# Other orders of the engines' steps in attention and in the recurrent layer, and the first output projection moved into the last attention unit

## The diff under test

Three things change. The lists of attention are cut at another place and partly reordered (units relabelled by one letter where the cut moved). The output projection of the first half, `project(0)`, no longer stands at the head of the middle part, behind attention's last waits, but hangs on the last value product (pv 11) of the last unit. The lists of the recurrent layer are cut at another place too, with some neighbouring steps swapped. What is computed stays the same.

```diff
--- before.py
+++ after.py
@@ -357,23 +357,23 @@
 
 ATT_ORDER = {
     "PE": """
-        E.st.28 E.pv.5 D.s1.17 E.st.29 E.st.30 E.st.31 D.s1.18 E.pv.6 E.st.32 E.st.33 D.s1.19 C.s1.0 E.st.34 E.st.35 E.pv.7 D.turn.1 E.st.36 E.st.37
-        E.pv.8 E.st.38 E.st.39 C.s1.1 D.st.0 D.st.1 C.s1.2 D.st.2 E.pv.9 D.st.3 C.s1.3 D.st.4 D.st.5 C.s1.4 E.pv.10 E.pv.11 D.st.6 C.s1.5 D.st.7
-        D.st.8 D.st.9 C.s1.6 D.pv.0 D.st.10 D.st.11 C.s1.7 D.st.12 C.s1.8 D.st.13 D.st.14 D.pv.1 C.turn.0 D.st.15 C.s1.9 D.st.16 D.st.17 C.s1.10
-        D.pv.2 D.st.18 D.st.19 C.s1.11 D.st.20 D.st.21 C.s1.12 D.pv.3 D.st.22 C.s1.13 D.st.23 D.st.24 D.st.25 C.s1.14 D.pv.4 C.s1.15 D.st.26 D.st.27
-        C.s1.16""",
+        D.s1.13 E.st.24 E.st.25 E.st.26 D.s1.14 E.pv.5 D.s1.15 E.st.27 E.st.28 E.st.29 D.s1.16 E.pv.6 E.st.30 D.s1.17 E.st.31 E.st.32 D.s1.18 E.pv.7
+        E.st.33 E.st.34 D.s1.19 E.st.35 E.pv.8 E.st.36 E.st.37 D.turn.1 C.s1.0 E.st.38 E.st.39 C.s1.1 D.st.0 D.st.1 C.s1.2 D.st.2 E.pv.9 C.s1.3
+        D.st.3 D.st.4 C.s1.4 E.pv.10 D.st.5 D.st.6 C.s1.5 E.pv.11 D.st.7 D.st.8 D.st.9 C.s1.6 D.pv.0 D.st.10 D.st.11 C.s1.7 D.st.12 C.s1.8 D.st.13
+        D.st.14 D.pv.1 D.st.15 C.s1.9 D.st.16 D.st.17 C.turn.0 D.pv.2 D.st.18 D.st.19 C.s1.10 D.pv.3 D.st.20 D.st.21 C.s1.11 C.s1.12 D.st.22 D.st.23
+        D.pv.4""",
     "ACT": """
-        E.st.22 E.o.0 E.st.23 E.st.24 E.st.25 E.st.26 E.st.27 E.st.28 E.st.29 E.st.30 E.st.31 E.st.32 E.st.33 E.st.34 E.st.35 E.st.36 E.st.37
-        E.st.38 E.st.39 D.st.0 D.st.1 D.st.2 D.st.3 D.st.4 D.st.5 D.st.6 E.o.1 D.st.7 D.st.8 D.st.9 D.st.10 D.st.11 D.st.12 D.st.13 D.st.14 D.st.15
-        D.st.16 D.st.17 D.st.18 D.st.19 D.st.20 D.st.21""",
+        E.o.0 E.st.21 E.st.22 E.st.23 E.st.24 E.st.25 E.st.26 E.st.27 E.st.28 E.st.29 E.st.30 E.st.31 E.st.32 E.st.33 E.st.34 E.st.35 E.st.36
+        E.st.37 E.st.38 E.st.39 D.st.0 D.st.1 D.st.2 D.st.3 D.st.4 D.st.5 D.st.6 E.o.1 D.st.7 D.st.8 D.st.9 D.st.10 D.st.11 D.st.12 D.st.13 D.st.14
+        D.st.15 D.st.16 D.st.17 D.st.18 D.st.19 D.st.20""",
     "DVE": """
-        B.s1.16 B.s1.17 B.s1.18 B.s1.19 B.nm A.s1.0 B.turn.1 A.s1.1 A.s1.2 A.s1.3 A.s1.4 A.s1.5 A.s1.6 A.s1.7 A.s1.8 A.turn.0 A.s1.9 A.s1.10 A.s1.11
-        A.s1.12 A.s1.13 A.s1.14 A.s1.15""",
+        B.s1.14 B.s1.15 B.s1.16 B.s1.17 B.s1.18 B.s1.19 B.nm B.turn.1 A.s1.0 A.s1.1 A.s1.2 A.s1.3 A.s1.4 A.s1.5 A.s1.6 A.s1.7 A.s1.8 A.s1.9 A.turn.0
+        A.s1.10 A.s1.11 A.s1.12 A.s1.13""",
     "POOL": """
-        D.hide.36 D.hide.37 D.hide.38 D.hide.39 C.hide.0 C.hide.1 C.hide.2 C.hide.3 C.hide.4 C.hide.5 C.hide.6 C.hide.7 C.hide.8 C.hide.9 B.cut.0
-        C.hide.10 C.hide.11 C.hide.28 C.hide.29 C.hide.30 B.v C.hide.31 C.hide.32 C.hide.33 B.cut.1 C.hide.34 C.hide.35""",
+        E.hide.9 E.hide.10 E.hide.11 D.cut.0 E.hide.28 E.hide.29 E.hide.30 E.hide.31 E.hide.32 E.hide.33 E.hide.34 E.hide.35 D.cut.1 E.hide.36
+        E.hide.37 E.hide.38 E.hide.39 D.hide.0 D.hide.1 D.hide.2 D.hide.3 D.hide.4 D.hide.5 C.v D.hide.6 D.hide.7 D.hide.8""",
     "SP": """
-        D.move B.qk B.rows.0 B.rows.1""",
+        D.qk D.rows.1 E.move C.rows.0""",
 }
 
 
@@ -889,7 +889,7 @@
     UP, DOWN, TURN_OUT, LOGITS = 2, (6, 0), 6, 2
     BEHIND = 3
     O_BANK = 0
-    AHEAD = (6, 34, 9)
+    AHEAD = (6, 34, 9, 11)
 
     DEN, SPREAD = (0, 4), (2, 6)
     den, HEADS = cst["den"], UNITS // KE * G
@@ -927,25 +927,26 @@
                              rec[:, n].rearrange("p c h -> p (c h)").unsqueeze(2).to_broadcast([P, TB * HEADS, D]), ACT.Copy).then_inc(widened, 1)
 
 
+    def project(pe, n):
+
+        if n == 0:
+            pe.wait_ge(ow.arrived, 32)
+        for k in range(KE):
+            pe.wait_ge(scaled, KE * n + k + 1)
+            for t in range(BT):
+                last = nc.tensor.matmul(ps[:, O_BANK + t // 2, (t % 2) * E:(t % 2 + 1) * E], yT[:, k, (n * BT + t) * P:(n * BT + t + 1) * P],
+                                        ow.wo[:, k, :], start=(k == 0 and t % 2 == 0), stop=(k == KE - 1), skip_group_check=True)
+        last.then_inc(projected, 1)
+
     ahead[("PE", "pv", AHEAD[0])] = lambda pe: turn_den(pe, 0)
     ahead[("ACT", "st", AHEAD[1])] = lambda act: widen(act, 0)
     ahead[("PE", "pv", AHEAD[2])] = lambda pe: spread_inverse(pe, 0)
+    ahead[("PE", "pv", AHEAD[3])] = lambda pe: project(pe, 0)
 
     def sync(sp):
         pass
 
     def tensor(pe):
-        def project(n):
-
-            if n == 0:
-                pe.wait_ge(ow.arrived, 32)
-            for k in range(KE):
-                pe.wait_ge(scaled, KE * n + k + 1)
-                for t in range(BT):
-                    last = nc.tensor.matmul(ps[:, O_BANK + t // 2, (t % 2) * E:(t % 2 + 1) * E], yT[:, k, (n * BT + t) * P:(n * BT + t + 1) * P],
-                                            ow.wo[:, k, :], start=(k == 0 and t % 2 == 0), stop=(k == KE - 1), skip_group_check=True)
-            last.then_inc(projected, 1)
-
         def turn(n):
 
             pe.wait_ge(o_norm.done, n + 1)
@@ -1006,7 +1007,6 @@
                                                 start=(k == 0 and i == 0), stop=(k == KE - 1 and i == 1))
             last.then_inc(uped, 1)
 
-        project(0)
         turn_den(pe, 1)
         keep_busy(nc, ps, ident, SPREAD[1], 16)
         turn(0)
@@ -1015,7 +1015,7 @@
             for c in range(NC):
                 up(n, c)
                 if n == 0 and c == 0:
-                    project(1)
+                    project(pe, 1)
                 if n + 1 < BLK and c == TURN:
                     turn(n + 1)
                 if n * NC + c >= BEHIND:
@@ -1290,19 +1290,19 @@
 
 ORDER = {
     "PE": """
-        L.pair.1 L.pair.2 O.w.1 E.proj.0.0.0 E.proj.0.0.1 X.ks.6 Y.o_turn O.s.1 S.k_turn.1 E.proj.0.1.0 X.w.6 E.proj.0.1.1 O.ks.2 S.y64 O.w.2 X.pw.6
-        X.s.6 O.s.2 S.z64 S.gate.0 O.ks.3 X.ks.7 S.gate.1 O.w.3 L.v_turn.0 X.w.7 S.y128 O.s.3 E.proj.1.1.0 E.proj.1.1.1 X.pw.7 O.ks.4 S.z128
-        L.k_turn.0 O.w.4 E.proj.2.0.0 O.s.4 L.v_turn.1 S.w.0 O.ks.5 E.proj.2.0.1 S.s.0 E.proj.2.1.0 O.w.5 E.proj.2.1.1 L.y32 S.ks.1 E.pair.0 Y.out
-        O.s.5 L.z32""",
+        O.w.1 E.proj.0.0.0 E.proj.0.0.1 X.ks.6 S.k_turn.1 O.s.1 Y.o_turn X.w.6 E.proj.0.1.0 O.ks.2 E.proj.0.1.1 S.y64 O.w.2 X.pw.6 X.s.6 O.s.2 S.z64
+        S.gate.0 O.ks.3 X.ks.7 S.gate.1 L.v_turn.0 O.w.3 X.w.7 S.y128 O.s.3 E.proj.1.1.0 E.proj.1.1.1 X.pw.7 O.ks.4 S.z128 L.k_turn.0 O.w.4
+        E.proj.2.0.0 O.s.4 L.v_turn.1 S.w.0 O.ks.5 E.proj.2.0.1 S.s.0 E.proj.2.1.0 E.proj.2.1.1 O.w.5 L.y32 S.ks.1 E.pair.0 Y.out O.s.5 L.z32
+        E.pair.1 E.pair.2""",
     "ACT": """
-        S.spread S.v_turn.1 L.tap.2.0 L.silu.0 X.w.5 L.tap.2.1 L.silu.1 S.y32 L.round Y.norm L.silu.2 O.w.1 L.blocks Y.o_turn E.tap.0.0 E.tap.0.1
-        X.w.6 S.y64 O.w.2 S.diag S.z64 O.w.3 X.w.7 X.pw.6 S.y128 E.tap.1.1 S.gate Y.og X.pw.7 L.v_turn.0 O.w.4 S.z128 X.round_wo S.w.0""",
+        L.round Y.norm S.v_turn.1 L.silu.2 O.w.1 L.blocks Y.o_turn X.w.6 X.round_wo E.tap.0.0 E.tap.0.1 S.y64 O.w.2 S.diag S.z64 O.w.3 S.gate X.pw.6
+        X.w.7 S.y128 E.tap.1.1 L.v_turn.0 Y.og O.w.4 S.z128 X.pw.7 S.w.0 L.spread E.silu.0 E.silu.1 E.tap.2.0 E.tap.2.1 O.w.5 L.y32""",
     "DVE": """
-        L.lanes Y.o_turn O.ks.2 S.k_turn.1 E.conv.0.0 X.s.6 O.s.2 E.conv.0.1 O.ks.3 X.ks.7 E.conv.0.2 O.s.3 X.pw.6 E.conv.1.0 O.ks.4 X.pw.7
-        E.conv.1.1 O.s.4 L.columns X.stats E.conv.1.2 O.ks.5 L.k_turn.0 L.turned S.s.0 E.decay E.conv.2.0 S.ks.1 E.conv.2.1 E.pair.0 E.conv.2.2
-        E.pair.1 O.s.5 E.pair.2 Y.out L.whole O.ks.6 S.s.1""",
+        L.lanes O.ks.2 Y.o_turn S.k_turn.1 E.conv.0.0 O.s.2 X.s.6 E.conv.0.1 O.ks.3 X.ks.7 E.conv.0.2 X.pw.6 O.s.3 O.ks.4 E.conv.1.0 E.conv.1.1
+        L.k_turn.0 O.s.4 X.pw.7 L.columns E.conv.1.2 X.stats O.ks.5 L.turned S.s.0 E.decay E.conv.2.0 S.ks.1 E.conv.2.1 E.pair.0 E.conv.2.2 E.pair.1
+        O.s.5 E.pair.2 Y.out L.whole O.ks.6 S.s.1""",
     "POOL": """
-        L.solve.2 L.solve.3 L.solve.4 E.scalars Y.og X.stats X.wo E.split L.qg E.solve.0 E.solve.1""",
+        L.solve.4 E.scalars Y.og X.stats E.split X.wo L.qg E.solve.0 E.solve.1 E.solve.2 E.solve.3""",
 }
```

## What the kernel has to compute

```python
def L0_attn(x, Wq, bq, Wk, bk, Wv, bv, Wo, bo):      # 32 query heads, 8 key/value heads, D = 8
    q, k, v = rope(x @ Wq + bq), rope(x @ Wk + bk), x @ Wv + bv
    att = softmax(where(causal, q @ k.T / sqrt(D), -inf))
    return (att @ v).reshape(b, t, E) @ Wo + bo
def L1_attn(x, ...):                                  # 16 heads, DK = DV = 128
    q, k, v = (silu(dwconv_causal(x @ W, conv_w, conv_b)) for W in (Wq, Wk, Wv))
    alpha, beta = sigmoid(x @ Wa + ba), sigmoid(x @ Wb + bb)
    # per token: err = S k - v;  S = alpha S - beta err k^T;  o = S q
    o = layernorm_per_head(o) * ln_w + ln_b
    return (o * sigmoid(x @ Wg)) @ Wo
x = layernorm(x + L0_attn(x)); x = layernorm(x + L0_ffn(x))
x = layernorm(x + L1_attn(x)); x = layernorm(x + L1_ffn(x))
```

## Baseline

| | |
|---|---|
| median of 3 runs | 824.71 us (824.02 to 827.47) |
| profiled execution, time | 828.24 us |
| its span on the slowest core | 826.5 us (other cores 809.0 to 820.2) |
| TensorE (PE) busy | 747.4 us, 90% |
| VectorE (DVE) busy | 601.9 us, 73% |
| ScalarE (ACT) busy | 531.0 us, 64% |
| GpSimd (POOL) busy | 416.0 us, 50% |
| mean granted TensorE clock | 0.959 |

### Profiler output for the unedited kernel

One profiled execution on the slowest core, in us unless ns is written; L12 is line 12 of the kernel. 1 busy time (PEld: TensorE's weight loads), 2 busy tenths in 40 slices (PEclk: granted clock), 3 DMA queues, 4 the chain that ended last, 5 costly groups with the idle time before them and its releaser, 6 DMA issues.

```text
span 826.5 us, 22294 instructions; the slowest of 8 cores (809.0 to 826.5 us)
## 1 busy us (share of the span) xinstructions
PE 747.4 (90%) x8803; PEld 540.5 (65%) x8803; DVE 601.9 (73%) x994; ACT 531.0 (64%) x1185; POOL 416.0 (50%) x978
## 2 busy tenths in 40 slices
PE   7998999999999999757689999999999999988975
PEld 3674333333324789646577888888888888877765
DVE  1787889988851656566578888888988888983335
ACT  1204888888887344334577788877888887875342
POOL 9033443445541134235545677667677766763122
PEclk9997999999999999987799999999999999997699
DMA  7262011110000000040211101222210222103000
GB/s 184 77 158 68 9 35 38 38 39 11 10 8 8 2 1 1 7 112 27 59 59 60 57 11 61 65 67 66 66 42 31 63 66 67 41 21 111 0 2 13
DMA packets 42712, 38.48 MB, mean 47 GB/s; under 512 B 9772, under 2 KB 36908, under 8 KB 42608
## 3 DMA queue, kind: packets, MB, share of 16 engines
q1 hardware_dynamic: 40972, 35.08, 15.2%
q10 hardware_dynamic: 1636, 1.97, 0.8%
HBM read 33.30 MB, written 2.36 MB: 43 GB/s over the span
## 4 chain that ended last, share of the span: by engine, by line
PE 24%; DVE 19%; POOL 5%; issue 5%; ACT 3%; DMA 2%; POOLq 0%; SPq 0%; DVEq 0%
DVE d_acc_kv L1932 8%; PE ps L1577 7%; DVE d_dec L1941 4%; PE ps L1709 3%; PE ps L1717 2%; PE ps L1696 2%; PE ps L1620 2%; DMA d_par<-in_dpar 2%; DVE d_ktok L1962 1%; POOL d_term L1525 1%; POOL d_inv L1532 1%; PE ps L1612 1%; DVE d_r_sb L1996 1%; PE ps L1677 1%; PE ps L1684 1%
## 5 line engine op out<-in xcount | busy, mean ns | idle before, releaser
L630 ACT ACTIVATE a_prob<-ps 128x512 f32<-128x512 f32 (+2 forms) x320 | 155.5, 561 | 61.0 <-PE ps L595 58.3
L659 DVE TENSOR_REDUCE a_mx<-ps 128x2 f32<-128x1024 f32 (+3 forms) x160 | 169.3, 1112 | 22.2 <-PE ps L577 17.9
L1577 PE MATMUL ps<-x1p,d_w_parts 128*128 128x512 f32 (+2 forms) x576 | 156.1, 397 | 20.4 <-DVE d_acc_kv L1932 18.7
L1932 DVE SCALAR_TENSOR_TENSOR d_acc_kv<-ps,d_par,d_acc_kv 128x1023 f32<-128x1023 f32 (+2 forms) x96 | 121.9, 1270 | 11.0 <-ACT d_acc_kv L1774 10.7
L1577 PEld LDWEIGHTS ps<-x1p,d_w_parts 128*128 128x128 f32 x576 | 97.1, 203 | 33.5 <-DVE d_acc_kv L1932 9.9
L530 POOL TENSOR_SCALAR_AFFINE_SELECT a_prob<-a_prob 128x128 f32<-128x128 f32 (+1 forms) x192 | 59.7, 326 | 76.1 <-ACT a_prob L630 73.6
L595 PE MATMUL ps<-q,k 51*128 51x512 bf16 (+2 forms) x320 | 81.2, 368 | 3.1 <-DVE a_mx L659 1.3
L609 PE MATMUL ps<-a_prob,a_v 128*32 128x512 f32 (+3 forms) x768 | 81.2, 502 | 2.5 <-POOL a_prob L530 2.3
L571 PE MATMUL ps<-k,q 48*128 48x512 bf16 (+3 forms) x384 | 68.2, 335 | 5.5 <-DVE a_mx L659 1.7
L1525 POOL TENSOR_TENSOR d_term<-d_lane,d_inv 128x24 f32<-128x24 f32 (+5 forms) x224 | 57.0, 254 | 17.6
L1532 POOL TENSOR_TENSOR d_inv<-d_inv,d_term 128x24 f32<-128x24 f32 (+5 forms) x224 | 56.3, 251 | 17.5
(11 more groups left out here) (252 smaller groups left out, 1657.1 us busy)
## 6 DMA issues: line engine op xcount, KB each, us to landing
d_wr<-in_dw SPq DMA_DIRECT2D x16, 512.0 KB, 6.0
d_abc<-scratch_alpha SPq DMA_DIRECT2D x16, 512.0 KB, 4.9
d_gb<-scratch_g SPq DMA_DIRECT2D x16, 128.0 KB, 3.0
d_wo<-in_wo SPq DMA_DIRECT2D x16, 128.0 KB
q<-a_nparts SPq DMA_DIRECT2D x96, 2.0 KB
x_tok<-in_x SPq DMA_DIRECT2D x2, 512.0 KB
d_acc_kv<-in_f_up SPq DMA_DIRECT2D x2, 512.0 KB, 4.1
l_h<-in_f_down SPq DMA_DIRECT2D x2, 512.0 KB, 5.8
```

The costliest lines, as they stand in the source:

```text
L630: inc(nc.scalar.activation(prob[:, y % PB, g:g + heads, off:], ps[:, PLACE["st", n, x], 0:heads * w].rearrange("p (h c) -> p h c", c=w), A ...
L659: inc(nc.vector.tensor_reduce(out, ps[:, bank:bank + 2, 0:heads * w].rearrange("p r (h c) -> p r h c", c=w), AX.X, ALU.max, negate=True), ...
L1577: last = nc.tensor.matmul(out, wp[g][:, k, i, :], xp[:, part, k, tokens], start=(k == 0 and j == 0), stop=(k == KE - 1 and j == 2))
L1932: inc(nc.vector.scalar_tensor_tensor(acc[i][:, d:], src, par[p][:, 4 * i + j:4 * i + j + 1], acc[i][:, d:], ALU.mult, ALU.add), "conv")
```

## On the chip

Change in run time: -1.4%.

The changed kernel takes 814.46 us (811.64 to 816.26, 4 runs), the kernel before 826.09 us beside it (824.02 to 828.02): ratio 0.9857, interval 0.9815 to 0.9898, so 11.6 us less. The profiled execution spans 814.5 us on its slowest core and 800.8 us on its fastest.

The account below looks back on a forecast made before the run. The prediction took TensorE, nearly full in attention and the recurrent layer, as the bound, so an order gives back little more than its idle time. From 824.7 us, minus 4, 1 and 0.8, it forecast about 819 us, range 812 to 828.

Parts of the forecast that it names:

- attention: In attention, later scores of the next unit and earlier value products clearly fill no wait; 1 us less taken.
- recurrent layer: In the recurrent layer, new lists fill VectorE's and TensorE's waits; two thirds of TensorE's 6.3 us idle, 4 us less.
- output projection: At attention's end, the first half's projection need not wait for the last copy out of the bank; 0.8 us less.
- The way to the other side: In attention, earlier value products make TensorE wait 1 us more in each of 8 units: 832 us; slower given 0.16.

## Afterwards

### Why the prediction was right or wrong

The forecast was 819 us (812 to 828) from 824.7, faster; measured were 814.46 against 826.09 us, so 11.6 us less where 5.8 had been forecast. Direction and range held. The three terms of the sum, attention, recurrent layer and output projection, measured 5.9 us together in the mean of the cores against the forecast 5.8, but only because one was too small and one too large, which is luck; the largest part of the gain had no term. In separate runs the new attention lists alone took 4.0 us off and the new recurrent lists alone 8.8 us.

**The main cause, which the prediction did not have.** About half of the gain is in the drain of the recurrent layer, the stretch from the last decay scan to the last state update, in which the last heads run out: 60.4 us before and 55.9 after in the mean of the eight cores, 4.5 of the 9.3 us by which the mean span fell. On the slowest core before it took 66.4 us. In the old order a 16 KB piece of TensorE's own program falls due about 22 us after the last scan, just as 1 MB of weights for the last layer starts to arrive (first packet at 21.9 to 22.8 us). The piece comes 1.3 to 2.7 us late, TensorE stops for 1.3 to 2.7 us in the middle of a batch of tiny products on seven of eight cores, and on five its granted clock is at half for 3.4 to 23.9 us in the rest of the drain. With the new order the piece comes at 18.9 to 21.0 us, just ahead of the weights. Three kernels show this from three sides. With the old order and the weights loaded about 15 us later, the drain was 55.6 to 57.4 us and the kernel took 821.5 us against 826.4. With the old order and the pieces shifted by a quarter, by 16 tiny products ahead of the recurrent layer, no core stopped and the drain was 55.6 to 56.7 us; the time, 824.6 against 826.4 us, shows no gain clear of noise, as the added products and half clock elsewhere took it back. With the new order and 56 such products, so that one piece fell into the weights again, all eight cores stopped and the drain was 57.1 to 59.8 us (823.5 us in one run); with 64 products, which leave the ends of the pieces in place, it was 55.4 to 55.6 us (820.3 us). So it is not the order as such that shortens the drain, but where it puts the ends of the program's pieces against one load.

The Trainium skill, "Runtime: NRT & Kernel Launch", section "Instruction fetch mechanics", says that an engine's program is refilled in blocks of 16 KiB and that crossing a block's end is mostly hidden. The traces agree on the size (packets of 16,384 bytes, about 260 recorded instructions apart), and on "mostly": 70 pieces come, and the one that fell due during a large load cost up to 2.7 us, with up to 23.9 us of half clock behind it.

**Attention: forecast 1 us, measured 3.2 in the mean of the cores, 4.5 with the attention lists alone.** With those lists alone the kernel took 822.79 us against 826.82. Five of the eight units went from 120.3 us to between 116.0 and 118.3 at full clock, and the last row maxima from 22.7 to 20.9 us. The prediction said that no wait was clearly filled and took 1 us: this term was too small. VectorE's wait of 1.65 us for a score tile, once in every unit, was in the trace of the kernel before and was not looked at; with the new lists the longest that comes in every unit is 0.4 us. Per unit the work of VectorE (21.6 to 21.8 us) and of ScalarE (20.2 us) is the same in the three orders measured, VectorE's idle time went from 2.4 to 1.7 us, and TensorE's busy time from 23.2 to 22.6 us. Why the same products keep TensorE busy for less time is not shown. A part of the new lists taken alone (two value products earlier and one score tile behind the transpose of the maxima) made units 1.0 us longer: the value product behind it waited 1.10 us per unit for GpSimd's masks instead of 0.3, and most of the loss is that. Which combination of moves gives the gain is left open.

The new lists also lose something that the prediction did not have: TensorE now waits 0.7 to 1.9 us, once or twice in five units, for a DMA that moves the row maxima. On three of the eight cores of the changed kernel the clock is at half for 3.4 to 10.2 us behind such a wait, and there five units take 120.5 to 122.7 us, no less than before; on the other five they take 117.0 to 118.5 us.

**Recurrent layer, steady part: forecast 4 us, measured 1.7.** From the fifth to the fifteenth decay scan, ten heads take 239.9 to 241.8 us before and 238.6 to 239.8 after on the cores at full clock, some 0.15 us per head, and up to the last scan the layer is 1.7 us shorter in the mean. The prediction priced this part at two thirds of TensorE's idle time, as VectorE's waits would be filled. The waits did move: the one ahead of the state update of chunk 4 went from 0.93 to 0.45 us and the one ahead of the query's convolution vanished, but the residual put there waits 1.04 us. The term was mis-sized: TensorE's idle time did not fall. Over these ten heads it is 0.6 to 0.75 us per head before and after, and what fell is TensorE's busy time, from 23.4 to 23.2 or 23.3 us per head. With the recurrent lists alone the kernel took 818.04 us against 826.82; the drain is the larger part of that. That ScalarE's order matters little was not tried by itself.

**Output projection: forecast 0.8 us, measured 1.0.** The prediction had the projection no longer wait for the last copy out of the bank, and this mechanism held. The gap between the last value product and the projection went from 0.9 us to none on every core, and stayed at 0.9 us with the attention lists alone. The norm behind it kept its length, so it comes 1.0 us earlier; this move was not run by itself.

**The way to the other side**, value products so early that TensorE waits 1 us more per unit for exponentials and masks, did not happen to the whole change. It did happen to the part of the attention lists taken alone: TensorE's wait for the masks grew from 0.3 to 1.10 us per unit, five units took 5.1 us longer, and the kernel took 839.79 us in one run against 826.38.

### What to carry to other kernels

Before pricing a reorder, list the waits that come in every period on each of the nearly full engines and look at what the new order does to each, and to the waits for masks and DMAs as well; a share of the fullest engine's idle time was a poor price here in both long stretches. A stop that ends in "issue", in the middle of work that was already released, is worth a look at the instruction packets and at what else the DMA engines carry then; with a large load started later by one more wait the kernel took 821.5 us instead of 826.4. A reordering that gains in such a place is fragile: the piece came only about 1 us ahead of the load, and 56 tiny products elsewhere in the program brought the stops back.

### What was not expected of the hardware

- A data load of 1 MB can delay a piece of TensorE's program: at 83 to 87% DMA share the piece came up to 2.7 us late and TensorE stopped for up to 2.7 us. With the load about 15 us later (2% DMA share) the longest stop was 0.5 us.
- The clock can cost more than the stop: on the core with 2.7 us of stop and 23.9 us at half clock behind it the drain was 66.4 us, on cores with 2.5 us of stops and no half clock 57.9 us, without either 55.7 us. Stretches of 3.4 us of half clock also came without a stop, on two cores of the changed kernel, whose drain was 56.8 us.
- A tiny f32 product counts as four recorded instructions of TensorE (64 products, 256 records), so many tiny products in a row use up a piece fast: 150 instructions in the 2 us ahead of the stop against 27 in the 2 us before.
- Busy time of TensorE is no fixed amount of work: in attention it was 23.2 us per unit before and 22.6 us after for the same products at full clock, in the recurrent layer 23.4 us per head before and 23.2 or 23.3 after, so an order can gain more than idle time.
